# The first phases of a 24-phase feed-forward, attention, feed-forward kernel: order of r and v, engine of the evictions, and the way of the third phase's transposes

**Trace summary.** How to read it: one execution, slowest core, us unless ns; L and a number is a source line. 1 busy time by engine, 2 the same in 40 slices (tenths; PEclk the granted TensorE clock), 3 DMA queues, 4 the chain that set the end, 5 groups by cost and what they waited for, 6 DMA issues and landing times.

```text
span 1165.0 us, 18247 instructions; the slowest of 8 cores (1162.3 to 1165.0 us)
## 1 busy us (share of the span) xinstructions
PE 1129.4 (97%) x5232; PEld 511.7 (44%) x5232; DVE 869.5 (75%) x1380; ACT 724.8 (62%) x1088; POOL 350.8 (30%) x508
## 2 busy tenths in 40 slices
PE   1899999999999999999999999999999999999997
PEld 1344444444444444444444444444444444444443
DVE  3586889877568788886586788987756878898633
ACT  4667486874656567777366746777563755777821
POOL 5522164620011136450101115563001102646100
PEclk9999999999999999999999999999999999999999
DMA  9998010114341001012441202011434100101211
GB/s 167 198 167 124 1 37 1 37 37 154 101 108 37 1 10 28 18 29 82 127 154 28 37 1 37 2 37 37 136 100 127 27 11 1 37 1 38 55 55 73
DMA packets 106513, 71.56 MB, mean 61 GB/s; under 512 B 90928, under 2 KB 91056, under 8 KB 106416
## 3 DMA queue, kind: packets, MB, share of 16 engines
q1 hardware_dynamic: 98352, 55.71, 18.5%
q0 software_dynamic: 8064, 14.68, 8.4%
HBM read 46.26 MB, written 16.78 MB: 54 GB/s over the span
## 4 chain that ended last, share of the span: by engine, by line
PE 93%; ACT 2%; DVE 2%; issue 2%; POOL 1%; DMA 1%; SPq 0%; DVEq 0%; ACTq 0%; POOLq 0%
PE G L347 44%; PE G L360 19%; PE G L362 19%; PE G L396 4%; PE G L398 4%; PE TD L398 1%; PE TD L396 1%; DVE S L549 1%; PE TD L424 1%; ACT X L706 1%; PE TD L329 1%; ACT zfm L668 1%; DVE X L486 1%; DMA R<-x 1%; ACT E L808 0%
## 5 line engine op out<-in xcount | busy, mean ns | idle before, releaser
L486 DVE SCALAR_TENSOR_TENSOR X<-zfm,small,X 128x512 bf16<-128x512 bf16 x448 | 325.0, 764 | 49.7 <-ACT X L706 49.7
L706 ACT ACTIVATE X<-zfm,sml_s 128x512 bf16<-128x512 bf16 x448 | 287.3, 708 | 1.9 <-PE G L347 1.9
L347 PE MATMUL G<-X,fwkt_s 128*128 128x512 bf16 x1024 | 228.8, 383 | 3.6 <-DVE X L486 3.1
L360 PE MATMUL G<-fwvt_s,E 128*128 128x512 bf16 x512 | 195.1, 381 | 0.0
L362 PE MATMUL G<-fwvt_s,E 128*128 128x512 bf16 x512 | 195.0, 381 | 0.0
L360 PE MATMUL G<-fwrt_s,X 128*128 128x512 bf16 x512 | 194.0, 379 | 0.0
L362 PE MATMUL G<-fwrt_s,X 128*128 128x512 bf16 x512 | 194.0, 379 | 0.0
L884 POOL TENSOR_SCALAR small<-small 128x1 f32<-128x1 f32 x96 | 27.9, 291 | 518.7 <-DVE small L477 473.6
L347 PEld LDWEIGHTS G<-X,fwkt_s 128*128 128x128 bf16 x1024 | 100.7, 98 | 127.8 <-issue 9.9
L515 DVE SCALAR_TENSOR_TENSOR E<-E,G 128x1024 f32<-128x1024 f32 x64 | 78.1, 1220 | 99.2 <-PE G L362 95.2
L643 ACT ACTIVATE ztm<-R,small 128x1024 bf16<-128x1024 f32 x96 | 117.5, 1231 | 43.3 <-POOL small L890 43.2
(11 more groups left out here) (69 smaller groups left out, 1277.0 us busy)
## 6 DMA issues: line engine op xcount, KB each, us to landing
R<-x SPq DMA_DIRECT2D x32, 512.0 KB, 3.8
out<-R SPq DMA_DIRECT2D x32, 512.0 KB, 2.7
fwkt_s<-fwkt POOLq DMA_DIRECT2D x8, 256.0 KB, 11.0
fwrt_s<-fwrt POOLq DMA_DIRECT2D x8, 256.0 KB, 19.3
fwvt_s<-fwvt POOLq DMA_DIRECT2D x8, 256.0 KB, 29.1
wkt_s<-wkt POOLq DMA_DIRECT2D x8, 256.0 KB, 18.3
wvt_s<-wvt POOLq DMA_DIRECT2D x8, 256.0 KB, 26.8
wrt_s<-wrt POOLq DMA_DIRECT2D x8, 256.0 KB, 35.2
```

Of the source, the lines that this page charges most:

```text
L347: last = t_.matmul(bank(f), w3[name][:, j, 128 * cc:128 * (cc + 1)], x[:, cc, :], start=cc == 0, stop=cc == 7)
L360: t_.matmul(bank(f), a, w3[name][:, cc, 0:512], start=cc == 0, stop=cc == 7)
L486: v.scalar_tensor_tensor(x, z3[seq_of(p)][:, cc, LEAD - 1:LEAD + BLK - 1], omu_ap(p, m, cc), x, ALU.mult, ALU.add).then_inc(vX, 1)
L706: s_.activation(xslot(p, m)[:, cc, :], z3[seq_of(p)][:, cc, LEAD:LEAD + BLK], AF.Identity, scale=mu_ap(p, m, cc)).then_inc(aM, 1)
```

**Timings so far.**

| | before |
|---|---|
| time, median of 3 runs | 1166.22 us |
| profiled execution, own time | 1166.52 us |
| its span (slowest core) | 1165.0 us |
| spans of the 8 cores | 1162.3 to 1165.0 us |
| TensorE busy | 1129.4 us (97%) |
| VectorE busy | 869.5 us (75%) |
| ScalarE busy | 724.8 us (62%) |
| GpSimd busy | 350.8 us (30%) |
| TensorE's share of the chain that ended last | 93% |

**Computes.**

```python
def wkv(k, v, time_decay, time_first):        # per head h, over the tokens
    ew = exp(-exp(time_decay)); u = time_first
    # each token: kt, vt of the head (64 channels)
    num = sa + exp(u + kt) * vt
    den = sb + max(sum(exp(u + kt)), 1e-6)
    sa  = ew * sa + exp(kt) * vt
    sb  = ew * sb + sum(exp(kt))
    # out = num / den

def attn(x):                                   # x_prev: x one token earlier
    k = (x * mix_k + x_prev * (1 - mix_k)) @ Wk.T
    v = (x * mix_v + x_prev * (1 - mix_v)) @ Wv.T
    r = sigmoid((x * mix_r + x_prev * (1 - mix_r)) @ Wr.T)
    return r * wkv(k, v, time_decay, time_first) @ Wo.T

def ffn(x):
    xr = mu_r * x + (1 - mu_r) * x_prev
    xk = mu_k * x + (1 - mu_k) * x_prev
    r = sigmoid(einsum('btc,dc->btd', xr, W_r))
    k_act = relu(einsum('btc,dc->btd', xk, W_k)) ** 2
    return r * einsum('btc,dc->btd', k_act, W_v)

x = x + 0.5 * ffn(layernorm(x))                # x: 16 x 2048 x 1024 f32
x = x + attn(layernorm(x))
x = x + 0.5 * ffn(layernorm(x))                # the same ffn weights
```

**Modification.** TensorE's first phase is written out on its own. Of k, the first four chunks run side by side, one input block at a time. All four r tiles are computed ahead of all four v tiles, three tiles side by side and the last alone, and phase 1's transposes lie among the v tiles. VectorE, not ScalarE, evicts the transposes, from two PSUM buffers in turn. VectorE and ScalarE get first phases of their own. Phase 2's tokens go by the DMA transpose. Loads and waits at the start are reordered. The diff, cut to its core:

```diff
-PET = 3
+PET = 2
...
-    Tp = TD[:, 0:BLK].bitcast(BF16)
+    th_0 = w_sb["wot"][:, 2 * C:6 * C].bitcast(F32)
...
-    def th(t):
+    def th(p, t):
+        if p == 0 and t >= 2:
+            return th_0[:, C * (t - 2):C * (t - 1)]
         o = 4 * BLK + C * (t % 2)
         return E[:, o:o + C]
+    def tbuf(n):
+        return TD[:, BLK * (n % 2):BLK * (n % 2 + 1)].bitcast(BF16)
+    def r_banks(p, t):
+        return fill_no(p) + 8 + (2 if p == 0 else 4) * t
+    def v_banks(p, t):
+        return r_banks(p, t) + (8 if p == 0 else 2)
...
-                for t in range(4):
-                    out += [(aTf, 4 * fi + t + 1)] * 2
-                    out += [(vU, 4 * fi + t + 1)] * 2
+                by_r = [[(aTf, 4 * fi + t + 1)] * 2 for t in range(4)]
+                by_v = [[(vU, 4 * fi + t + 1)] * 2 for t in range(4)]
+                if p == 0:
+                    out += sum(by_r + by_v, [])
+                else:
+                    out += sum((r + v for r, v in zip(by_r, by_v)), [])
...
         def transposes(p, t):
             n = 4 * p + t
             t_.wait_ge(aN, n + 1)
-            if n > 0:
-                t_.wait_ge(aEv, n)
+            if n >= 2:
+                t_.wait_ge(vEz, n - 1)
             z = ztm[n % 2]
             last = None
             for cc in range(8):
-                last = t_.transpose(Tp[:, cc * 128:(cc + 1) * 128],
+                last = t_.transpose(tbuf(n)[:, cc * 128:(cc + 1) * 128],
                                     z[:, cc * 128:(cc + 1) * 128], idb)
             last.then_inc(sT, 1)
...
             f0 = fill_no(p)
             for j in range(8):
                 chunk(p, 0, name, j, f0 + j).then_inc(sK, 1)
-                if j % 2 == 1 and 0 < p < PET - 1:
-                    transposes(p + 1, j // 2)
...
+        def first_phase():
+            x = xslot(0, 0)
+            for cc in range(8):
+                t_.wait_ge(vX, cc + 1)
+                for j in range(4):
+                    if cc == 0:
+                        weight_ready(0, "fwkt", j)
+                    mm = t_.matmul(bank(j),
+                                   w3["fwkt"][:, j, 128 * cc:128 * (cc + 1)],
+                                   x[:, cc, :], start=cc == 0, stop=cc == 7)
+                    if cc == 7:
+                        mm.then_inc(sK, 1)
+            for j in range(4, 8):
+                chunk(0, 0, "fwkt", j, j).then_inc(sK, 1)
+            def pair(f, a, name, cc):
+                t_.matmul(bank(f), a, w3[name][:, cc, 0:512],
+                          start=cc == 0, stop=cc == 7)
+                return t_.matmul(bank(f + 1), a, w3[name][:, cc, 512:1024],
+                                 start=cc == 0, stop=cc == 7)
+            x = xslot(0, 1)
+            for cc in range(8):
+                t_.wait_ge(vX, 8 + cc + 1)
+                weight_ready(0, "fwrt", cc)
+                for t in range(3):
+                    f = r_banks(0, t)
+                    if cc == 0:
+                        bank_free(f)
+                        bank_free(f + 1)
+                    mm = pair(f, x[:, cc, 128 * t:128 * (t + 1)], "fwrt", cc)
+                    if cc == 7:
+                        mm.then_inc(sR, 1)
+            token_tile(0, 3, r_banks(0, 3), lambda cc: x[:, cc, 384:512],
+                       "fwrt").then_inc(sR, 1)
+            t_.wait_ge(vKa, 8)
+            for cc in range(8):
+                weight_ready(0, "fwvt", cc)
+                for t in range(3):
+                    f = v_banks(0, t)
+                    if cc == 0:
+                        bank_free(f)
+                        bank_free(f + 1)
+                    mm = pair(f, ka(cc)[:, 128 * t:128 * (t + 1)], "fwvt", cc)
+                    if cc == 7:
+                        mm.then_inc(sV, 1)
+                if cc == 3:
+                    transposes(1, 0)
+                elif cc == 6:
+                    transposes(1, 1)
+            transposes(1, 2)
+            transposes(1, 3)
+            token_tile(0, 3, v_banks(0, 3), lambda cc: ka(cc)[:, 384:512],
+                       "fwvt").then_inc(sV, 1)
...
                 if t == 0:
-                    if p == 0:
-                        for u in range(4):
-                            transposes(1, u)
...
@@ vector_program @@
-        v.wait_ge(sC, 16 * 3)
-        v.tensor_scalar(omu, sml[:, 0:40], -1.0, 1.0, ALU.mult, ALU.add)
         for s in range(2):
             v.memset(z3[s][:, :, 0:LEAD], 0.0)
         v.memset(small[:, 107:125], 0.0)
+        v.wait_ge(sSml, 16)
+        v.tensor_scalar(omu, sml[:, 0:40], -1.0, 1.0, ALU.mult, ALU.add)
         v.drain().then_inc(sPro, 1)
...
+        def evict_z(p, t):
+            n = 4 * p + t
+            v.wait_ge(sT, n + 1)
+            v.tensor_copy(z3[seq_of(p)][:, :,
+                                        LEAD + 128 * t:LEAD + 128 * (t + 1)],
+                          tbuf(n).rearrange("p (cc t) -> p cc t",
+                                            cc=8)).then_inc(vEz, 1)
...
+        def first_phase():
+            for t in range(4):
+                stats(0, t)
+            for t in range(4):
+                evict_z(0, t)
+            for m in range(2):
+                for cc in range(8):
+                    mix(0, m, cc)
+            for j in range(8):
+                square(0, j)
+            for t in range(4):
+                stats(1, t)
+            evict_z(1, 0)
+            evict_z(1, 1)
+            gated_tile(0, 0)
+            evict_z(1, 2)
+            evict_z(1, 3)
+            for cc in range(4):
+                mix(1, 0, cc)
+            gated_tile(0, 1)
+            for cc in range(4, 8):
+                mix(1, 0, cc)
+            gated_tile(0, 2)
+            residual(0, 0)
+            stats(2, 0)
+            gated_tile(0, 3)
+            residual(0, 1)
+            stats(2, 1)
+            residual(0, 2)
+            stats(2, 2)
+            residual(0, 3)
+            stats(2, 3)
+            for cc in range(8):
+                mix(1, 1, cc)
...
@@ scalar_program @@
-            if q < PET:
-                if j == 1:
-                    evict_z(q, 0)
-                    norm(q, 2)
-                elif j == 3:
-                    evict_z(q, 1)
-                elif j == 5:
-                    evict_z(q, 2)
-                elif j == 6:
-                    norm(q, 3)
-                    column_before(q)
-                elif j == 7:
-                    evict_z(q, 3)
-            elif from_load(q):
+            if from_load(q):
...
+        def first_phase():
+            column_before(0)
+            for t in range(4):
+                norm(0, t)
+            for m in range(2):
+                for cc in range(8):
+                    mu_z(0, m, cc)
+            for j in range(8):
+                relu(0, j)
+            column_before(1)
+            for t in range(3):
+                tanh_tile(0, t)
+            norm(1, 0)
+            tanh_tile(0, 3)
+            norm(1, 1)
+            norm(1, 2)
+            norm(1, 3)
+            for m in range(2):
+                for cc in range(8):
+                    mu_z(1, m, cc)
+            norm(2, 0)
+            norm(2, 1)
...
@@ gpsimd_program @@
         g.wait_ge(sLoad[0][0], 16)
-        weight("fwkt", 0, 8)
-        g.wait_ge(sC, 16 * 3)
-        for t in range(4):
+        weight("fwkt", 0, 2)
+        g.wait_ge(sSml, 16)
+        rstd(0, 0)
+        weight("fwkt", 2, 4)
+        for t in range(1, 4):
             rstd(0, t)
+        weight("fwkt", 4, 8)
         weight("fwrt", 0, 8)
...
@@ sync_program @@
+        def loaded(p, t):
+            y.dma_start(rtile(p, t),
+                        x_d[rows(p, t), :]).then_inc(sLoad[p][t], 16)
+        y.dma_start(sml[:], sml_d).then_inc(sSml, 16)
+        loaded(0, 0)
+        y.dma_start(idb, idf_d).then_inc(sIdb, 16)
+        for t in range(1, 4):
+            loaded(0, t)
+        y.dma_start(two[:], two_d).then_inc(sTwo, 16)
+        y.wait_ge(sW["fwrt"][2], 16)
+        for t in range(4):
+            loaded(1, t)
```

More of the change, by code:

```diff
@@ L231, in _build_nc @@
     sW = {n: [sem(f"w_{n}{k}") for k in range(8)] for n in WNAMES}
-    sC = sem("consts")
+    sSml = sem("sml_loaded")
+    sIdb = sem("identity_loaded")
+    sTwo = sem("two_loaded")
     sLoad = [[sem(f"load{s}{t}") for t in range(4)] for s in range(2)]
@@ L254, in _build_nc @@
     aN = sem("z_normed")
-    aEv = sem("z_evicted")
     aZ = sem("z_before")
@@ L264, in _build_nc @@
     vS = sem("mean_var")
+    vEz = sem("z_evicted_by_dve")
     vX = sem("mixed")
@@ L406, in o_banks_free @@
                     t_.wait_ge(vDs, 3 * ai + 3)
-                    t_.wait_ge(aEv, 4 * PET)
+                    t_.wait_ge(vEz, 8)
                 else:
@@ L420, in attn @@
                     t_.wait_ge(vE, 7 * (ai + 1))
+                    t_.wait_ge(sTwo, 16)
                     if ai > 0:
@@ L440, in attn @@
             last.then_inc(sO, 1)
-        t_.wait_ge(sC, 16 * 3)
```

(57 more changed lines are left out.)

**Outcome.** Slower: a run takes 1.7% more time than it did.

The changed kernel took 1185.7 us (median of four runs, 1184.74 to 1186.74), against 1166.1 us before: a ratio of 1.0169 with a 95% interval of 1.0158 to 1.0181, so 1.7% slower, some 19.5 us. The times named are those of runs in which no die ran at a lowered clock (such runs of the kernel before took 1192.6 us or more), and where a kernel has only such runs, the spans of the cores of a die at full clock stand in their place.

A forecast was written before the change was run, and what follows sets the result against it. TensorE was taken to bound the kernel, so only time removed before phase 2 counts: an earlier phase 0, partly lost to VectorE's backlog, starts phase 2 5.5 us sooner, giving 1160.8 us, range 1155.5 to 1166.0 us.

The forecast's parts named there:

- the strongest way to end slower: Phase 2's DMA transposes queue behind weights on full DMA engines and block ScalarE's phase 1 relus: over 10 us, giving 1172 us.
- the sum: Up to phase 2: its start moves from 126.65 us to near 121 us, 5.5 us sooner, and all later phases shift.
- The first k matmul: Start of phase 0 on TensorE: first matmul near 21.5 us instead of 27.40 us.
- VectorE's work left over from phase 0: Before phase 1's r: about 29 us of VectorE work behind 62 us, so r starts near 91 us.
- the k stage of phase 0: 64 matmuls at 0.216 us each need 13.8 us instead of 19.24 us, no longer paced by the mixes.
- phase 0 ended near 69 us, not 66 us: End of phase 0: near 66 us instead of 82.76 us.

**Why the prediction was wrong.**

**The measured outcome and its cause.** The kernel became 19.5 us slower, and the cause is the move of phase 2's transposes to DMA while the weights load. With the transposes put back on TensorE the rebuilt kernel took 1165.6 to 1166.2 us; with the transposes kept and wvt, wrt and wot held back until they had landed, 1164.8 us; the move alone, in the kernel before (where it also starts wot's load some 10 us earlier), cost about 17 us a core. Of the 19.5 us, 18.8 us were lost by the start of phase 2 (145.45 us against 126.65 us).

**Where the forecast failed.** It said 1160.8 us, 5.5 us faster, with 1155.5 to 1166.0 us as the range. It named the very mechanism that came true, transposes behind weights on full DMA engines that hold up ScalarE's relus, as the strongest way to end slower. But it put it outside its range, at over 10 us, and let the transposes cost nothing in the sum. The failed step is that no price was taken for them. They took 18.6, 28.6, 18.8 and 5.6 us to land beside the weight loads and 3.1 us elsewhere. Phase 2's four normalized tiles pass through two buffers, so ScalarE waited 13.79 and 11.31 us for the first two landings before it could write the third and fourth tile, and TensorE idled 12.88 and 8.78 us for the relus behind them. The chain that ended last holds two landings that share a buffer, 28.60 and 5.64 us. That the time stayed within 2% of before, which had been given a chance of 0.98, is no merit of the sum: it had the change going the other way.

**The price was in the trace of before.** The loads of x in the kernel before show it, first the four issued between 23.6 and 29 us, then the page's median for all 32 of them (KB each, median us to landing):

```profile
R<-x SPq DMA_DIRECT2D x4, 512.0 KB, 13.2
...
R<-x SPq DMA_DIRECT2D x32, 512.0 KB, 3.8
```

Loads by the same SyncE queue, beside the same kind of weight traffic, needed 9.1 to 17.4 us. That is 2.4 to 4.6 times the page's median; as an estimate, applied to 3.1 us, it gives 7 to 14 us a transpose and 15 to 28 us for the two that share a buffer, 9 to 22 us more than they take quiet. Put into the sum in place of nothing, it would have turned the 5.5 us of gain into a loss, if nothing of it was hidden behind other work. Measured were 34.2 us for the two, 28.0 us more than quiet.

**How the engines were shared.** With wot alone held back, the first two transposes had 2,112 packets of about 250 bytes in flight beside 1,387 weight packets of 1.8 KB between 82 and 101.8 us. In the 5 us from 90 us on, when both queues were at work throughout, 404 transpose packets went beside 407 weight packets: one for one, so the small packets went at the pace of the large ones. In each single microsecond of that stretch the two counts differ by at most 4. No transpose packet shows before 86 us, 4 us after the first issue; the cause of that is open. By the two counts a transpose's 1,056 packets take some 13 us and the pair's 2,112 some 26 us (an estimate); the pair landed 18.7 and 15.6 us after issue, as the weights ran out before it did. With no weights beside them a transpose's packets went in a burst of under 2 us and landed 3.1 to 3.9 us after issue. The Trainium skill says on its page "DMA: Bandwidth & Descriptors", section "Queues, rings and completion order", that each DMA engine goes round-robin between its queues, a packet at a time. By that rule a queue of many small packets beside one of large ones gets few bytes, and the trace agrees: 0.10 MB against 0.74 MB in those 5 us, at equal counts of packets.

**What held.** The first k matmul was forecast near 21.5 us and came at 20.98 us. That VectorE's work left over from phase 0 would set the earliest start of phase 1's r was right: forecast 91 us, its mixes ended at 93.4 us, after 28.4 us of such work where 29 us had been forecast. What made it late is a second term of the sum, the k stage of phase 0, priced at 13.8 us for 64 matmuls at 0.216 us each and measured at 16.7 us. Its stretches in the changed kernel (columns as in the earlier trace rows):

```profile
23.00:25.00 2.00, 2.00 (x6) 0.73 (x5) 2.00 (x4) 2.00 (x4) 2.00 (x5) 1.00 1.04 149
27.00:30.80 3.80, 3.80 (x20) 1.66 (x19) 3.66 (x6) 2.43 (x5) 0.00 (x0) 1.00 1.05 155
```

The first 14 matmuls followed each other by 0.43 us and took 585 to 631 ns each, which is the pace of phase 1's first r matmuls (634 ns, from 103 us on), where the granted clock was 0.50; here the row says 1.00, and which of the two holds is open. These 14 at about twice the price make the 2.9 us. The trace of before has this too: seven matmuls 0.66 us apart and then ten 0.43 us apart, up to 36.3 us. The forecast had put the whole excess of that stage down to the mixes. So phase 0 ended near 69 us, not 66 us. With the DMA transposes unharmed phase 2 started at 124.2 us and the kernel took 1164.8 us (measured with the weights held back), not 121 us and 1160.8 us. So even without its main error the forecast would have been 3 to 4 us too good. The rebuilt prologue, for its part, is worth about 1 us or less: 1165.6 to 1166.2 us with phase 2 on TensorE, 1164.8 us with the weights held back, 1165.96 us in one run of the kernel before beside them.

**Why so little.** The first matmul comes 6.4 us earlier and phase 0 ends some 14 us earlier, but phase 1 could not use it: VectorE had 25 us of evictions, gatings, residuals, statistics and mixes in a row, so with the transposes put back on TensorE r began only 5.0 us earlier, and TensorE's idle time before it cost clock (a mean of 0.94 over the 31 us that followed, against 1.00 before). Phase 2 gained 1.8 us. Most of that went again behind the start of phase 2, in the attention phases, where TensorE waits for VectorE's sums; the totals of that wait with the transposes put back, and before (us, times, longest):

```profile
PE TD L504 <- DVE S L689: 2.2, 5, 0.5
...
PE TD L424 <- DVE S L549: 1.1, 4, 0.3
```

With 0.5 us that the profile puts down to no other engine, TensorE waited 2.7 us behind the start of phase 2, against 1.1 us before. What made these sums later was not tried.

**What to carry to other kernels.**

A transfer that is cheap in steady state must be priced by what transfers of the same queue took in the stretch where it is put; if the DMA engines' share there is near 1, take the worst landing and multiply by the number of landings that stand in series through the buffers. Here that gives 28 us, where 34.2 us were measured. Where such a transfer is wanted, hold back the bulk loads that are not needed soon: here wvt and wrt could be issued some 40 us later at no cost. And a faster prologue is worth only what the next stage's busiest engine lets through.

**What was not expected of the hardware.**

- One DMA transpose of 128 x 1024 bf16 is 1,056 packets of about 250 bytes; it landed in 3.1 us alone, in 15.6 to 28.6 us beside 256 KB weight loads, and in 5.6 us beside the tail of one.
- The eviction of 128 x 1024 bf16 from PSUM took VectorE 0.69 us and ScalarE 1.01 us; the prediction had allowed 1.2 us, from VectorE's f32 read of as many elements.
- Between packets of 250 bytes and packets of 1.8 KB the DMA engines went one for one: 404 beside 407 in 5 us.
- The loss was not in bytes: in the stretch 82 to 121.8 us the four transposes moved 1.05 MB beside 4.20 MB of weights, and still set the pace of the core.
